# The second product of the routed experts in five matmuls of 128 rows

## The diff under test

w2 is laid out on the host as 256 rows: rows 0 to 127, then the last 48 rows and 16 of zeros, twice. `hid` becomes two blocks of 128 columns: the first 128 hidden columns, then the other 48 with 16 zeros, twice; Silu writes them in two instructions and the zeros are written once. After the second transpose, `hT_hi` has 128 rows for each block. VectorE makes the low part of the first block in `hT_lo`, and writes the low part of the last 48 columns over rows 64 to 111 of the second block of `hT_hi`. One matmul with that block makes two terms of these 48 columns; another with the low part of w2, whose rows 64 to 127 in that block are a second copy, takes the third: five matmuls.

In the third term the second copy of the low weights meets the low part of `hT` too, so for these 48 columns the product low by low is added as well.

```diff
+REST = HID - P
...
-        raw2 = [sb(f"{name}_raw{p}", [HK, 2, DIM]) for p in range(2)]
+        raw2 = [sb(f"{name}_raw{p}", [P, 2, DIM]) for p in range(2)]
...
-        again = [raw2[p][:, :, :] for p in range(2)] + [router.rows[0][0:HK, 2 * p:2 * p + 2, 0:DIM] for p in range(2)]
+        again = [raw2[p][:, :, :] for p in range(2)] + [router.rows[0][:, 2 * p:2 * p + 2, 0:DIM] for p in range(2)]
...
-                        to = (w13, w2)[j // 2][0][0:(P, HK)[j // 2], j % 2, e, :]
+                        to = (w13, w2)[j // 2][0][:, j % 2, e, :]
...
-                    vec.tensor_tensor(w2[1][0:HK, :, e, :], again[e % 4], w2[0][0:HK, :, e, :].bitcast(F32), ALU.subtract
+                    vec.tensor_tensor(w2[1][:, :, e, :], again[e % 4], w2[0][:, :, e, :].bitcast(F32), ALU.subtract
...
-        hid = [sb(f"hid{p}", [P, HID]) for p in range(2)]
-        hT_hi, hT_lo = ([sb(f"hT_{n}{p}", [HK, 2, P], F32R) for p in range(2)] for n in ("hi", "lo"))
+        hid = [sb(f"hid{p}", [P, 2, P]) for p in range(2)]
+        hT_hi, hT_lo = ([sb(f"hT_{n}{p}", [P, k, P], F32R) for p in range(2)] for n, k in (("hi", 2), ("lo", 1)))
...
-                        nc.scalar.copy(hT_hi[q][:, :, :], ps_t[q][0:HK, 0:2 * P].rearrange("p (k t) -> p k t", k=2)
+                        nc.scalar.copy(hT_hi[q][:, :, :], ps_t[q][:, 0:2 * P].rearrange("p (k t) -> p k t", k=2)
...
-                        nc.scalar.activation(hid[q][:, :], hid_in[:, :], ACT.Silu).then_inc(hid_ready, 1)
+                        nc.scalar.activation(hid[q][:, 0, :], hid_in[:, 0:P], ACT.Silu)
+
+                        nc.scalar.activation(hid[q][:, 1, :].rearrange("p (a b) -> p a b", a=2)[:, :, 0:REST],
+                                             hid_in[:, P:HID].unsqueeze(1).to_broadcast([P, 2, REST]), ACT.Silu
+                                             ).then_inc(hid_ready, 1)
...
-                        nc.vector.tensor_tensor(hT_lo[q][:, :, :], ps_t[q][0:HK, 0:2 * P].rearrange("p (k t) -> p k t", k=2),
-                                                hT_hi[q][:, :, :].bitcast(F32), ALU.subtract).then_inc(hT_lo_ready, 1)
+                        nc.vector.tensor_tensor(hT_lo[q][:, 0, :], ps_t[q][:, 0:P], hT_hi[q][:, 0, :].bitcast(F32), ALU.subtract)
+                        rest = hT_hi[q][P // 2:P // 2 + REST, 1, :]
+                        nc.vector.tensor_tensor(rest, ps_t[q][P // 2:P // 2 + REST, P:2 * P], rest.bitcast(F32), ALU.subtract
+                                                ).then_inc(hT_lo_ready, 1)
...
+                last_terms = [(0, 0, 0, P), (1, 0, 0, P), (0, 1, 0, P), (0, 0, 1, P), (0, 1, 1, P)]
...
-                            last = nc.tensor.transpose(ps_t[q][0:HK, k * P:(k + 1) * P], hid[q][:, k * HK:(k + 1) * HK], ident)
+                            last = nc.tensor.transpose(ps_t[q][:, k * P:(k + 1) * P], hid[q][:, k, :], ident)
...
-                        for m, (a, b, k) in enumerate(terms):
-                            last = nc.tensor.matmul(ps_y[q][:, 0:DIM], hT[a][q][:, k, :],
-                                                    w2[b][0:HK, k, bass.ds(expert, 1), :].rearrange("p a n -> p (a n)"),
-                                                    start=(m == 0), stop=(m == len(terms) - 1))
+                        for m, (a, b, k, rows_used) in enumerate(last_terms):
+                            last = nc.tensor.matmul(ps_y[q][:, 0:DIM], hT[a][q][0:rows_used, k, :],
+                                                    w2[b][0:rows_used, k, bass.ds(expert, 1), :].rearrange("p a n -> p (a n)"),
+                                                    start=(m == 0), stop=(m == len(last_terms) - 1))
...
-                return inp["w2"][(j - 2) * HK:(j - 1) * HK, e * DIM:(e + 1) * DIM]
+                return inp["w2"][(j - 2) * P:(j - 1) * P, e * DIM:(e + 1) * DIM]
...
+def stack_rest(w):
+    rest = np.concatenate([w[P:HID], np.zeros((P // 2 - REST, w.shape[1]), w.dtype)])
+    return np.ascontiguousarray(np.concatenate([w[0:P], rest, rest]))
...
-        "w2": c(d["L1_ffn_w2_routed"].transpose(1, 0, 2).reshape(HID, -1)),
+        "w2": stack_rest(d["L1_ffn_w2_routed"].transpose(1, 0, 2).reshape(HID, -1)),
```

More of the change, by code:

```diff
@@ L1276, in routed_tiles @@
         first, hid_in = sb("first", [P, HID]), sb("hid_in", [P, HID])
-        hid = [sb(f"hid{p}", [P, HID]) for p in range(2)]
-        hT_hi, hT_lo = ([sb(f"hT_{n}{p}", [HK, 2, P], F32R) for p in range(2)] for n in ("hi", "lo"))
+        hid = [sb(f"hid{p}", [P, 2, P]) for p in range(2)]
+        hT_hi, hT_lo = ([sb(f"hT_{n}{p}", [P, k, P], F32R) for p in range(2)] for n, k in (("hi", 2), ("lo", 1)))
+        hid_cleared = sem(name + "_hid_cleared")
         def ps(n):
@@ L1349, in step @@
                         q = (p - 1) % 2
+                        if isinstance(i, int) and i == 1:
+                            act.wait_ge(hid_cleared, 1)
                         if some(i - 1):
@@ L1389, in step @@
                         nc.vector.tensor_copy(y[qn % RING][:, :], ps_y[q][:, 0:DIM]).then_inc(y_filled[qn], 1)
+                for q in range(2):
+                    cleared = nc.vector.memset(hid[q][:, :, :], 0.0)
+                cleared.then_inc(hid_cleared, 1)
                 run(dve, step, 4)
@@ L1598, in raw_of @@
                     return inp["w13"][j * P:(j + 1) * P, e * 2 * HID:(e + 1) * 2 * HID]
-                return inp["w2"][(j - 2) * HK:(j - 1) * HK, e * DIM:(e + 1) * DIM]
+                return inp["w2"][(j - 2) * P:(j - 1) * P, e * DIM:(e + 1) * DIM]
             def again_of(e):
-                return inp["w2"][:, e * DIM:(e + 1) * DIM].rearrange("(k p) n -> p k n", p=HK)
+                return inp["w2"][:, e * DIM:(e + 1) * DIM].rearrange("(k p) n -> p k n", p=P)
             spread(nc, sem, name + "_spread", X, norm, ident,
@@ L1888, in macaron_kernel @@
             combine_and_store(nc, sem, "combine", X, norm, shares, y_dram, out)
+def stack_rest(w):
+    import numpy as np
+    rest = np.concatenate([w[P:HID], np.zeros((P // 2 - REST, w.shape[1]), w.dtype)])
+    return np.ascontiguousarray(np.concatenate([w[0:P], rest, rest]))
 def lay_out(a):
```

## The program it belongs to

```python
def _L1_ffn_ref(x, gate_w, gate_b, w1_shared, w2_shared, w3_shared, w1_routed, w2_routed, w3_routed):
    ...
    logits = jnp.einsum('ed,btd->bte', gate_w, x)
    scores = jax.nn.sigmoid(logits) + gate_b
    weights, indices = jax.lax.top_k(scores, TOP_K)
    ...
    h1 = jnp.einsum('btd,edc->btec', x, w1_routed)
    h2 = jnp.einsum('btd,edc->btec', x, w3_routed)
    h3 = jax.nn.silu(h1 * h2)
    experts_out = jnp.einsum('btec,ecd->bted', h3, w2_routed)
    routed_out = jnp.einsum('bted,bte->btd', experts_out, router_probs)
    return shared_out + routed_out
...
x = x + 0.5 * _L0_ffn_ref(_layernorm(x), ...)
x = x + _L0_attn_ref(_layernorm(x), ...)
x = x + 0.5 * _L0_ffn_ref(_layernorm(x), ...)
x = x + 0.5 * _L1_ffn_ref(_layernorm(x), ...)
x = x + _L1_attn_ref(_layernorm(x), ...)
x = x + 0.5 * _L1_ffn_ref(_layernorm(x), ...)
```

## Where the time went without the edit

| | |
|---|---|
| time, median of 3 | 1982.47 us (1981.55 to 1983.8) |
| profiled execution: time / span | 1987.16 us / 1985.4 us |
| TensorE matmul, busy share of the span | 77% |
| VectorE | 65% |
| ScalarE | 40% |
| GpSimd | 34% |
| mean granted TensorE clock | 0.868 |
| stretch 950 to 1130 us (routed tiles): TensorE / VectorE / ScalarE / GpSimd busy | 177.56 / 122.79 / 99.53 / 79.14 us of 180 |
| granted TensorE clock there | 1.00 |

### Profiler output for the unedited kernel

How to read it: one execution, slowest core, us unless ns; L and a number is a source line. 1 busy time by engine, 2 the same in 40 slices (tenths; PEclk the granted TensorE clock), 3 DMA queues, 4 the chain that set the end, 5 groups by cost and what they waited for, 6 DMA issues and landing times. The chain is left out here.

```text
span 1985.4 us, 40246 instructions
## 1 busy us (share of the span) xinstructions
PE 1520.5 (77%) x10176; PEld 1218.8 (61%) x10177; DVE 1298.4 (65%) x3562; ACT 791.5 (40%) x1947; POOL 669.8 (34%) x762
## 2 busy tenths in 40 slices
PE   3969999999787665189999956786656099999940
PEld 3958333333676555179999953444655099999940
DVE  5854577777666656456666659885665456666658
ACT  2124456555112443145555531112543155555520
POOL 0000344433200477624444430000577534444420
PEclk9989799999888777589999987887767599999975
DMA  5027323331001344644444445201343644444457
GB/s 163 1 87 262 116 79 86 94 95 32 0 1 37 106 154 139 207 111 120 120 121 119 119 149 193 85 0 37 131 146 135 206 114 118 123 120 122 120 191 279
DMA packets 178659, 230.28 MB, mean 116 GB/s; under 512 B 67560, under 2 KB 136008, under 8 KB 177992
## 3 DMA queue, kind: packets, MB, share of 16 engines
q1 hardware_dynamic: 146884, 150.68, 26.2%
q0 software_dynamic: 26112, 73.44, 10.1%
q10 hardware_dynamic: 5584, 5.25, 0.8%
HBM read 134.87 MB, written 101.06 MB: 119 GB/s over the span
## 5 line engine op out<-in xcount | busy, mean ns | idle before, releaser
L1448 POOL DMA_INDIRECT y_rows<-moe_routed_y,moe_routed_dest x288 | 276.1, 959 | 396.9 <-DVE moe_routed_y L1389 387.2
L990 POOL DMA_INDIRECT expert_rows<-moe_spread_router_rows,moe_spread_router_slot_i x192 | 192.5, 1003 | 431.0 <-DVE moe_spread_router_slot_i L982 374.9
L1424 PE MATMUL moe_routed_ps_h<-moe_w_hi,moe_routed_xT_hi 128*128 x576 | 212.2, 368 | 1.0 <-DVE moe_routed_xT_lo L1368 1.0
L611 ACT ACTIVATE at_w<-at_s 128x1024 f32<-128x1024 f32 x192 | 155.6, 811 | 127.5 <-PE at_s L671 124.0
L1368 DVE TENSOR_TENSOR moe_routed_xT_lo<-moe_routed_ps_x,moe_routed_xT_hi 128x256 fp32r<-128x256 f32 x288 | 122.2, 424 | 100.9 <-ACT moe_routed_xT_hi L1339 100.6
L1424 PE MATMUL moe_routed_ps_h<-moe_w_lo,moe_routed_xT_hi 128*128 x576 | 187.6, 326 | 0.0
L1424 PE MATMUL moe_routed_ps_h<-moe_w_hi,moe_routed_xT_lo 128*128 x576 | 187.5, 325 | 0.0
L1408 PE MATMUL moe_routed_ps_x<-ident,moe_routed_rows 128*128 128x128 f32 x576 | 113.7, 279 | 90.0 <-DMA moe_routed_rows<-expert_rows 82.6
L1380 DVE TENSOR_TENSOR moe_routed_hid_in<-moe_routed_first,moe_routed_ps_h 128x176 f32<-128x176 f32 x288 | 97.1, 337 | 108.0 <-ACT moe_routed_first L1353 106.8
L690 PE MATMUL at_o<-at_w,at_v 128*32 128x512 f32 (+3 forms) x1536 | 167.0, 508 | 0.0
L1435 PE MATMUL moe_routed_ps_y<-moe_w_hi,moe_routed_hT_hi 88*128 x576 | 162.6, 282 | 0.3
(11 more groups left out here) (250 smaller groups left out, 3758.8 us busy)
## 6 DMA issues: line engine op xcount, KB each, us to landing
moe_routed_rows<-expert_rows SPq DMA_DIRECT2D x288, 128.0 KB, 2.1
parts<-pr_parts SPq DMA_DIRECT2D x16, 1024.0 KB, 5.9
sm_sm_combine_rows<-y_rows SPq DMA_DIRECT2D x32, 512.0 KB, 4.5
combine_rows<-y_rows SPq DMA_DIRECT2D x32, 512.0 KB, 6.0
Q_staged<-parts SPq DMA_DIRECT2D x192, 64.0 KB
K_staged<-parts SPq DMA_DIRECT2D x192, 64.0 KB
moe_raw<-in_w SPq DMA_DIRECT2D x64, 176.0 KB
moe_spread_raw<-in_w SPq DMA_DIRECT2D x64, 88.0 KB
```

What stands on the lines that cost most here:

```text
L611: nc.scalar.activation(w[n % W_BUFS][:, :, c:], ps_s[n % S_SLOTS][:, :, c:], ACT.Relu).then_inc(w_ready[0], 1)
L990: self.nc.gpsimd.indirect_dma_start(out=self.xg[:, :], out_offset=bass.IndirectOffsetOnAxis(ap=self.slot_i[p][:, k, j:j + 1], axis=0), in_ ...
L1424: last = nc.tensor.matmul(ps_h[q][:, 0:2 * HID], xT[a][q][:, k, :], w13[b][:, k, bass.ds(expert, 1), :].rearrange("p a n -> p (a n)"), sta ...
L1448: nc.gpsimd.indirect_dma_start(out=out[:, :], out_offset=bass.IndirectOffsetOnAxis(ap=dest[:, p:p + 1].bitcast(I32), axis=0), in_=y[p % RI ...
```

## Expected

The prediction took TensorE to pace the routed tiles, with a ScalarE and VectorE ring becoming as long as its tile. A 23 us gain over 288 tiles less 12 us for w2 loads gave 1971 us; it predicted 1970, range 1957 to 1984.

## Measured

The edit hardly moved the run time (+0.37%).

| | before | after |
|---|---|---|
| time, median of 6 | 1982.68 us (1978.74 to 1983.9) | 1989.51 us (1986.28 to 1992.18) |
| ratio, 95% interval | | 1.0037 [1.0024, 1.0051] |
| first to last copy of y, first mixture / second | 307.6 / 307.5 us | 309.8 / 309.8 us |
| second w2 load, first to last subtraction, first / second | 15.7 / 16.2 us | 16.8 / 17.3 us |
| TensorE busy, 950 to 1130 us | 177.56 us | 165.92 us |

The change makes the kernel 6.8 us slower (1989.51 - 1982.68).

What follows compares the result with a forecast made beforehand.

Steps and rivals of the forecast that it cites:

- TensorE's tile: Routed tiles: five matmuls for six remove 0.12 us, a wider transpose adds 0.02 us, so 2.12 us becomes 2.02 us.
- The ring hid_in, hid, xT_hi, xT_lo, hT_lo, hid_in: ScalarE and VectorE in routed tiles: 1.76 us with 0.36 us of slack before, 2.00 to 2.03 us after the change.
- Silu in two parts: ScalarE in routed tiles: parts of 0.20 and 0.19 us for 0.25 us whole, 0.14 us more in each tile.
- hT_lo in two parts: VectorE in routed tiles: two parts of 128 at about 1 ns per element cost 0.08 to 0.1 us more.
- A ring as long as TensorE's tile: Routed tiles: 2.03 to 2.05 us per tile, a gain of 0.08 us, 23 us over 288 tiles.
- The longer w2 load: Second w2 load before the routed tiles: 45% more bytes cost about 6 us for each mixture, 12 us in all.
- The prediction's own sum: Whole kernel: 23 us gained in the tiles against 12 us lost on w2 loads, -11 us, giving 1971 us.
- strongest way to the other side: Routed tiles: the ring reaches 2.14 us and sets the pace, losing 6 us beyond the 12, 2000 us; slower had chance 0.16.

## Review

### Why the prediction was wrong

The prediction was 1970 us, 11 us faster than before; the kernel became 6.8 us slower. The main cause: VectorE's second subtraction in a tile works on partitions 64 to 111, while its neighbours start at partition 0. It begins only when the instruction ahead of it has ended, and hid_in only when it has ended itself. That costs about 0.19 us in a ring between ScalarE and VectorE (hid_in, hid, the next tile's xT_hi, xT_lo and hT_lo, then hid_in again), which at 2.11 us becomes longer than TensorE's 2.00 us for a tile, and as long as a tile took before (2.12 us). With this one instruction moved to partitions 0 to 47, and nothing else, the kernel took 1965.1 us: 24.4 us less than the change as it was made, and 0.94% less than the kernel before.

Point by point:

- **TensorE's tile, said to fall from 2.12 to 2.02 us: right.** It measured 2.00 to 2.01 us inside a turn of the loop (the loop works through eight tiles in a turn). A matmul of 128 rows starts 0.12 us after the one ahead of it, as one of 88 rows did.
- **The ring hid_in, hid, xT_hi, xT_lo, hT_lo, hid_in, named as the thing to watch: right in kind.** Moving the two Silu instructions one step later, which opens the ring and changes no work, took the kernel from 1989.5 to 1967.5 us; the same move in the kernel before gave 1984.2 us, no gain. So the ring held the tiles after the change and not before it.
- **Silu in two parts, 0.14 us more: right.** 0.39 us from hid to xT_hi (0.22 + 0.17), against 0.25 us.
- **hT_lo in two parts, said to cost 0.08 to 0.10 us more: this is the term that failed.** From its start to that of hid_in it takes 0.62 us (0.29 + 0.33). In the kernel before it was 0.33 us, where hid_in waited for nothing, so the two parts cost 0.29 us more. The prediction's ring of 1.76 us held the whole 0.41 us of hT_lo, so in its sum this step stood at 0.49 to 0.51 us; even against that it took 0.11 to 0.13 us more. The estimate took the time per element and let the parts overlap. Two parts that both start at partition 0 do: 0.39 us to hid_in with the cut alone in the kernel before, 0.43 us (0.20 + 0.23) in the changed kernel with the second part moved there, so 0.06 to 0.10 us more than one, about what the prediction said. The part from partition 64 does not. The Trainium skill, in "VectorE: DVE Perf Modes", section "Two Vector instructions with no wait between them", states that a VectorE instruction is held until all earlier ones have finished if an input or its output starts in another quadrant (a group of 32 partitions) than the last one in that memory. By that rule both the second subtraction and hid_in are held, and the traces agree: 0.29 us behind a 0.28 us instruction and 0.33 us behind a 0.29 us one, against 0.20 and 0.23 us with the same partition start.
- **A ring as long as TensorE's tile, 2.03 to 2.05 us for a tile and a gain of 0.08 us for each of 288: wrong, because the ring came out at 2.11 us.** Before the change a tile took 2.12 us, so nothing was left to gain. The 0.1 us by which the ring is longer than TensorE's work doesn't show inside a turn, where TensorE runs at 2.00 us on its lead. The lead is gone at the end of the turn (0.17 us from xT_lo to its product, 1.15 us before), and TensorE stands 1.3 us at the turn. From 950 to 1130 us it stood 14.1 us at eleven turns, against 2.4 us at ten before the change, and a turn of eight tiles took 17.56 us, against 17.48 us.
- **The turn of the loop was in no term.** Also with the ring out of the way, TensorE stands 0.57 to 0.75 us at a turn for 0.17 to 0.29 us before, which gives back part of the 0.12 us saved in each tile: the stage of 144 tiles falls by 9.9 us (307.6 to 297.7), 0.07 us for a tile. The traces say in part why. From the end of the xT_lo that TensorE's last tile in a turn needs, to the first transpose of the next turn, it takes 3.2 to 3.4 us before the change, and 3.15 to 3.3 us after it, with the second subtraction left out and with it moved (3.4 to 3.7 us with the two Silu moved). What TensorE still has to do fills less of that time when its tile is shorter and its lead smaller (1.15 us before, 0.8 us with the second subtraction moved, 0.17 us after the change), and the rest shows as a wait.
- **The longer w2 load, 12 us: too large.** With w2 widened alone the kernel took 1984.6 us, 2.2 us more (interval -0.2 to 5.2 us, not clear of zero). The prediction scaled 1.07 us for an expert with the bytes, as if the transfer ran at its limit. After the change 15 loads of 256 KB came in 16.8 us, or 234 GB/s, where 15 of 176 KB came in 15.7 us, or 172 GB/s, before it; over both mixtures of all runs it was 15.7 to 17.3 us and 15.0 to 16.2 us. A load of 256 KB landed 3.8 to 4.0 us after its issue (medians after the change) and there are four buffers for them, which gives about 1 us for each load. That the number of buffers sets most of the time is inferred from this; no run changed it.

The sum by what was measured: 2.2 and 2.3 us more in the two stages of tiles, and 2.2 us for the load, 6.7 us of 6.8 us. That it fits so closely is luck in part: the 2.2 us for the load isn't clear of zero, and with w2 widened alone the second load itself lasted 16.0 and 15.7 us in the two mixtures, no longer than the 15.7 and 16.2 us before. With the second subtraction from partition 0: twice -9.9 us and +2.2 us, -17.6 us, where the runs gave -18.8 us (1983.83 to 1965.08). The prediction's own sum of -11 us would have had the right direction for that kernel and missed it by 8 us, with a gain put too large by 3 us (23 for 19.8) and a cost put too large by 10.

The prediction's strongest way to the other side, a ring of 2.14 us that sets the pace and 2000 us, was the right mechanism, at a sixth of the chance. What stays open is what fills the 3.2 us at a turn. The profile names no releaser for TensorE's wait there; in the program TensorE reads eleven expert numbers at the start of each turn, and no run tried it without.

### What to carry to other kernels

When a change shortens the engine that sets the pace and puts small instructions on others, close the ring that those others form among themselves, with the start-to-start time of each instruction, and ask of every new VectorE instruction at which partition its operands start: here a part that starts elsewhere than its neighbours cost its whole duration, and delayed the next one too. If the ring comes out within some per cent of the pacing engine, move one step of it to another place in the program before the change is judged; here an order, or 64 partitions, decided between 0.4% slower and 0.7 to 0.9% faster. A turn of the loop has a price of its own, which here showed the more, the smaller the lead of the pacing engine and the shorter its tile, so count it once for every turn.

### What the runs showed of the hardware

- A VectorE instruction of 48x128 that starts at partition 64 behind one that starts at 0 begins 0.29 us after the start of a 0.28 us instruction, and the next one, from partition 0 again, 0.33 us after it; with all at partition 0 it is 0.20 and 0.23 us.
- A matmul with 128 rows starts 0.12 us after the last, the same as with 88, and its weights take 188 ns to load, as they did.
- TensorE's transposes at the start of a turn of the loop came 0.2 to 0.35 us late with a tile of 2.12 us, 0.57 to 0.75 us with one of 2.00 us, and 1.3 us where the ring had used up its lead.
- Sixteen of SyncE's loads through four buffers, from the first to the last use, took 15.7 to 17.3 us with 128 partitions (256 KB each) and 15.0 to 16.2 us with 88 (176 KB), for 45% more bytes.
